# Deformable convolutions on one core: blending weights placed in PSUM, a three-part ring for the dense ones, two tap banks in the two middle segments

### What is the reference?

```python
x = x + relu(batchnorm(deform(gn(x))))                       # L0
y = gn(x)
z = gelu(batchnorm(modulated_deform_conv(y, offset1, mask1)))      # C1
x = x + gelu(batchnorm(modulated_deform_conv(z, offset2, mask2)) + y)  # C2

def bilinear_gather(x, py, px):
    y0, x0 = floor(py), floor(px)
    ly, lx = py - y0, px - x0
    corners = ((y0, x0, (1-ly)*(1-lx)), (y0, x0+1, (1-ly)*lx), (y0+1, x0, ly*(1-lx)), (y0+1, x0+1, ly*lx))
    ...
    acc = acc + (wgt * valid) * take(x, clip(yi)*W + clip(xi))
...
return einsum('bckhw,ock->bohw', samp, weight)
```

### What does the change do?

- The corner weights of gathered tiles (three buffers of 144 columns) move from SBUF into one PSUM bank, W4. OFFC and OFFT share one bank to make room.
- The tent weights of dense tiles (W9) move from SBUF into the PSUM bank OUT[1], as a ring of three half tiles of 162 columns. The product that forms them (now `outer`) is made once per half tile: the first half as before, the second in the dense step before the tile's own, behind the first group of its third unit.
- OUT[1] is also the third tap bank. Half tiles of the two middle segments (pairs 1 and 2, which run beside dense tiles) now use two tap banks; those of the last pair, and the strips, still use three.
- The sides from which gathered tiles form their corner weights get a place of their own (SIDES_G, where W9 was), apart from those of dense tiles.
- Since OFFC and OFFT share a bank, TensorE waits for the readers of the transposed offsets before it convolves, no longer before it transposes. In a step with a half tile, the convolution for the next half tile now stands behind the last three taps (`taps_half(half, 1, 2)`), where it stood ahead of them.
- A dense step no longer waits for `prep_v`, but for `dense_weights` at each half.

```diff
@@ -97,7 +97,6 @@
         IDX = sb("IDX", [128, GBUF, IDXS], u32)
-        W4 = sb("W4", [128, 2, IDXS, CORNERS])
         FMAX = sb("FMAX", [128, IDXS * 2])
@@ -110,7 +109,6 @@
         GT_C2 = SIDE3[:, 0:2 * IDXS].rearrange("p (n two) -> p n two", two=2)
-        WEIGHTS = [W4[:, 0], W4[:, 1], SIDE3[:, 4 * IDXS:8 * IDXS].rearrange("p (n s) -> p n s", s=CORNERS)]
         FLAT = sb("FLAT", [128, IDXS])
@@ -129,7 +127,8 @@
         WOFF = [offset_weights(0, L0), offset_weights(648, C1), offset_weights(7088, C2)]
-        W9 = arena(1620, 648).rearrange("p (q n s) -> p q n s", q=2, n=IDXS)
+        SIDES_G = arena(1620, 6 * IDXS).rearrange("p (n two s) -> p n two s", two=2, s=3)
+        GT_G = arena(1620 + 6 * IDXS, 2 * IDXS).rearrange("p (n two) -> p n two", two=2)
         WIN = [arena(2268 + 1600 * i, 1600).rearrange("p (d f) -> p d f", d=SH) for i in range(2)]
@@ -192,12 +191,15 @@
         BTP = [ps(f"BTP{i}", [128, 512]) for i in range(2)]
-        OFFC = ps("OFFC", [128, 512])
-        OFFT = ps("OFFT", [128, 512])
+        OFF = ps("OFF", [128, 512])
+        OFFC, OFFT = OFF[:, 0:256], OFF[:, 256:512]
+        W4 = ps("W4", [128, 512])
+        WEIGHTS = [W4[:, i * IDXS * CORNERS:(i + 1) * IDXS * CORNERS].rearrange("p (n s) -> p n s", s=CORNERS) for i in range(GBUF)]
         RED = [ps(f"RED{i}", [128, 512]) for i in range(2)]
...
         TAP = BTP + [OUT[1]]
+        W9 = [OUT[1][:, i * 18 * 9:(i + 1) * 18 * 9].rearrange("p (n s) -> p n s", s=9) for i in range(3)]
 
@@ -217,6 +219,7 @@
         win_loaded = [sem(f"win_loaded{i}") for i in range(2)]
+        dense_weights = sem("dense_weights")
         prod = sem("prod")
@@ -573,6 +576,9 @@
 
+        def tap_banks(p):
+            return TAPB if p == PAIRS - 1 else 2
+
         def unit(now, b, kind):
@@ -973,8 +979,18 @@
 
-                def convolve_within(seg, t, q, n, md):
+                def convolve_within(seg, t, q, n, md, masks):
                     pe.wait_ge(seg.z.off_evac, n)
+                    if seg.kind == "s":
+                        pe.wait_ge(seg.z.mask_ready, masks)
+                    else:
+                        pe.wait_ge(seg.z.prep_v, PREP * (n - 1) + 1)
+                    on.convolve_halves(seg, t, q, n, md)
+
+                def convolve_after_tile(seg, t, q, n, md, tile_prep):
+                    pe.wait_ge(seg.z.off_evac, n)
+                    pe.wait_ge(main.prep_v, PREP * (n - 1) + 2)
+                    pe.wait_ge(main.mask_ready, tile_prep[4] + 1)
                     on.convolve_halves(seg, t, q, n, md)
@@ -1008,20 +1024,6 @@
 
-                def turn_within(seg, t, q, n, md, masks):
-                    if masks is None:
-                        pe.wait_ge(seg.z.prep_v, PREP * n)
-                    elif seg.kind == "s":
-                        pe.wait_ge(seg.z.mask_ready, masks)
-                    else:
-                        pe.wait_ge(seg.z.prep_v, PREP * (n - 1) + 1)
-                    on.turn_offsets(seg, t, q, n, md)
-
-                def turn_after_tile(seg, t, q, n, md, tile_prep):
-                    pe.wait_ge(main.prep_v, PREP * (n - 1) + 2)
-                    pe.wait_ge(main.mask_ready, tile_prep[4] + 1)
-                    on.turn_offsets(seg, t, q, n, md)
-
                 def project_images(step, tt):
@@ -1081,10 +1083,11 @@
                         c = 18 * h + 9 * im + k
-                        if c >= TAPB:
-                            pe.wait_ge(weighted1, c + 1 - TAPB)
+                        banks = tap_banks(p)
+                        if c >= banks:
+                            pe.wait_ge(weighted1, c + 1 - banks)
                         row = strip_row(seg, t // 2) + t % 2 * 2 + k // 3 - 1 - BELOW1 - r0
-                        nc.tensor.matmul(TAP[c % TAPB][:, 0:TAPW1], TX1[p][im][:, k, :],
+                        nc.tensor.matmul(TAP[c % banks][:, 0:TAPW1], TX1[p][im][:, k, :],
                                          XT1[p][:, im, row:row + WY1, :].rearrange("p w c -> p (w c)"),
@@ -1145,16 +1148,16 @@
                     on.project_units(step, [tiles[1], halves[0]], 5)
+                    on.taps_half(half, 1, 2)
                     if half.prep:
-                        on.convolve_within(*half.prep)
-                    on.taps_half(half, 1, 2)
+                        on.convolve_after_tile(*half.prep, step.prep)
                     on.turn_unit(step, 2)
...
                     if half.prep:
-                        on.turn_after_tile(*half.prep, step.prep)
+                        on.turn_offsets(*half.prep)
                     on.project_units(step, tiles[3:4], 7)
@@ -1256,15 +1259,15 @@
                             if sprep and b == 1:
-                                on.turn_within(*sprep, masks)
+                                on.turn_offsets(*sprep)
                             if gprep and b == 3:
-                                on.turn_within(*gprep, masks)
+                                on.turn_offsets(*gprep)
                             on.taps_of(now, b, 1)
...
                             if sprep and b == 0:
-                                on.convolve_within(*sprep)
+                                on.convolve_within(*sprep, masks)
                             if gprep and b == 2:
-                                on.convolve_within(*gprep)
+                                on.convolve_within(*gprep, masks)
                             on.taps_of(now, b, 2)
@@ -1716,6 +1719,8 @@
                         dve.wait_ge(prep_v, n0 + 2)
+                        if md:
+                            dve.wait_ge(dense_weights, 2 * md)
                         nc.vector.tensor_scalar(SIDES[:, :, :, 0], Q[:, :, :], -1.0, 0.0, ALU.mult, ALU.max).then_inc(prep_v, 1)
@@ -1729,17 +1734,25 @@
                         dve.wait_ge(prep_v, n0 + 7)
-                        if past(md, 2):
-                            dve.wait_ge(prod, 12 * (md - 1))
-                        nc.vector.tensor_tensor(out=W9[:, q].rearrange("p n (dy dx) -> p n dy dx", dy=3),
-                                                in0=SIDES[:, :, 0, :].unsqueeze(3).to_broadcast([128, IDXS, 3, 3]),
-                                                in1=SIDES[:, :, 1, :].unsqueeze(2).to_broadcast([128, IDXS, 3, 3]),
-                                                op=ALU.mult).then_inc(prep_v, PREP - 7)
+                        on.outer(md, 0)
+                        dve.sem_inc(prep_v, PREP - 7)
+
+                def outer(md, tt):
+                    half = 2 * md + tt
+                    if half > 2:
+                        dve.wait_ge(prod, 6 * (half - 2))
+                    of = slice(18 * tt, 18 * tt + 18)
+                    nc.vector.tensor_tensor(out=W9[half % 3].rearrange("p n (dy dx) -> p n dy dx", dy=3),
+                                            in0=SIDES[:, of, 0, :].unsqueeze(3).to_broadcast([128, 18, 3, 3]),
+                                            in1=SIDES[:, of, 1, :].unsqueeze(2).to_broadcast([128, 18, 3, 3]),
+                                            op=ALU.mult).then_inc(dense_weights, 1)
 
...
                             on.tents(k, seg, t, q, n, md)
+                        if t == 0:
+                            on.outer(md, 1)
                         return
@@ -1757,7 +1770,7 @@
                     z, s = seg.z, seg.s
-                    sides, above = (SIDES_C2, GT_C2) if seg.tiles is REST else (SIDES, GT)
+                    sides, above = (SIDES_C2, GT_C2) if seg.tiles is REST else (SIDES_G, GT_G)
                     prep_v = z.prep_v
@@ -1809,7 +1822,7 @@
                     z, s = seg.z, seg.s
-                    sides = SIDES_C2 if seg.tiles is REST else SIDES
+                    sides = SIDES_C2 if seg.tiles is REST else SIDES_G
                     prep_v = z.prep_v
@@ -2030,7 +2043,7 @@
                         out=PRODS1[p][(6 * half.i + at) % 2][:, :, j * C:(j + 1) * C],
-                        in0=TAP[c % TAPB][:, 0:TAPW1].rearrange("p (w c) -> p w c", w=WY1),
+                        in0=TAP[c % tap_banks(p)][:, 0:TAPW1].rearrange("p (w c) -> p w c", w=WY1),
                         in1=TY1[p][:, (half.t % 2 * 2 + im) * TAPS + k, :].unsqueeze(2).to_broadcast([128, WY1, C]),
@@ -2085,20 +2098,22 @@
                     d, prep = step.i, step.prep
-                    dve.wait_ge(main.prep_v, PREP * step.n)
                     for b in range(UNITS):
...
                             dve.wait_ge(win_loaded[tt], 16 * (d + 1))
+                            dve.wait_ge(dense_weights, 2 * d + tt + 1)
                         win = WIN[tt][:, :, :].rearrange("p y (x c) -> p y x c", c=R2)[:, :, :, im * C:(im + 1) * C]
...
                             for j in range(TPG):
-                                w9 = W9[:, step.q, b * TAPS + TPG * gr + j, :].rearrange("p (dy dx) -> p dy dx", dy=3)
+                                w9 = W9[(2 * d + tt) % 3][:, im * TAPS + TPG * gr + j, :].rearrange("p (dy dx) -> p dy dx", dy=3)
```

(2 more changed lines are left out.)

### What did one profiled run look like?

How to read it: one execution, slowest core, us unless ns; L and a number is a source line. 1 busy time by engine, 2 the same in 40 slices (tenths; PEclk the granted TensorE clock), 3 DMA queues, 4 the chain that set the end, 5 groups by cost and what they waited for, 6 DMA issues and landing times. The chain is left out here.

```text
span 10476.9 us, 123281 instructions
## 1 busy us (share of the span) xinstructions
PE 6655.2 (64%) x46325; PEld 5067.8 (48%) x46325; DVE 4804.0 (46%) x11223; ACT 2159.0 (21%) x3327; POOL 4950.0 (47%) x4909
## 2 busy tenths in 40 slices
PE   7945445434655664666665666767767775786777
PEld 7834334323444543444543444445545554564555
DVE  7834444434444543444553333334444443444444
ACT  1211111111111111111111111123322332332332
POOL 0054554544454444444444455545555554555555
PEclk9967667656777776777776677777878887887887
DMA  4222222222222212222221111122212222221222
GB/s 132 93 67 64 62 62 64 63 68 56 62 62 63 69 55 58 63 61 60 65 64 50 51 49 47 47 63 60 61 51 70 59 61 56 63 61 52 66 55 58
DMA packets 366225, 653.49 MB, mean 62 GB/s; under 512 B 113896, under 2 KB 272488, under 8 KB 357736
## 3 DMA queue, kind: packets, MB, share of 16 engines
q0 software_dynamic: 156672, 321.18, 12.1%
q1 hardware_dynamic: 209000, 324.67, 10.1%
HBM read 599.42 MB, written 46.07 MB: 62 GB/s over the span
## 5 line engine op out<-in xcount | busy, mean ns | idle before, releaser
L842 POOL DMA_INDIRECT G<-table,IDX x4896 | 4935.9, 1008 | 5474.7 <-DVE SUM L1945 3497.1
L2098 DVE TENSOR_TENSOR ARENA<-ARENA 128x288 f32<-128x288 f32 x3744 | 1445.8, 454 | 1206.6 <-remote 903.4
L1064 PE MATMUL RED<-IDENT,ARENA 128*96 128x128 f32 x11232 | 1477.7, 296 | 610.7 <-DVE ARENA L2098 404.8
L1002 PE MATMUL OFFC<-PAD,ARENA 128*54 128x128 f32 (+1 forms) x10944 | 1119.2, 338 | 961.4 <-issue 918.5
L1064 PEld LDWEIGHTS RED<-IDENT,ARENA 128*96 128x96 f32 x11232 | 1371.0, 138 | 710.3 <-issue 685.5
L1404 ACT ACTIVATE SAMP<-RED 96x384 f32<-96x384 f32 x1024 | 498.5, 487 | 4744.4 <-remote 2408.0
L1002 PEld LDWEIGHTS OFFC<-PAD,ARENA 128*54 128x54 f32 (+1 forms) x10944 | 857.0, 155 | 1234.1 <-issue 1188.2
L1209 PE MATMUL BTP<-PAD,ARENA 80*128 x2304 | 841.9, 489 | 514.8 <-issue 374.5
L1209 PEld LDWEIGHTS BTP<-PAD,ARENA 80*128 80x128 f32 x2304 | 432.5, 211 | 689.3 <-issue 616.8
L1218 PE MATMUL RED<-IDENT,ARENA 128*96 128x128 f32 x3840 | 567.2, 301 | 245.8 <-issue 151.8
L1931 DVE TENSOR_TENSOR G<-G,W 128x1152 f32<-128x1152 f32 x476 | 643.2, 1351 | 23.6 <-DMA G<-table,IDX 21.0
(11 more groups left out here) (209 smaller groups left out, 7169.4 us busy)
## 6 DMA issues: line engine op xcount, KB each, us to landing
ARENA<-wtab SPq DMA_DIRECT2D x208, 800.0 KB, 4.2
G<-table,IDX POOLq DMA_INDIRECT x4896
ARENA<-xo SPq DMA_DIRECT2D x96, 720.0 KB
table<-TB SPq DMA_DIRECT2D x64, 384.0 KB
X<-xo SPq DMA_DIRECT2D x64, 360.0 KB
X<-x SPq DMA_DIRECT2D x2, 3200.0 KB, 22.4
out<-X SPq DMA_DIRECT2D x20, 320.0 KB
wtab<-TB SPq DMA_DIRECT2D x16, 384.0 KB
```

The source lines that it names most:

```text
L842: pool.indirect_dma_start(G[:, b, k, :], None, tables[seg.table], bass.IndirectOffsetOnAxis(ap=IDX[:, q, b * TAPS + k:b * TAPS + k + 1], a ...
L1002: last = nc.tensor.matmul(out_, WOFF[s][:, k, cols], in_, start=(k == 0), stop=(k == TAPS - 1 and not strip))
L1064: last = nc.tensor.matmul(RED[b % 2][0:TPG * C, gr * 128:(gr + 1) * 128], PROD[gr][:, sft, :], IDENT[:, :], start=(sft == 0), stop=(sft == ...
L2098: last = nc.vector.tensor_tensor(out=PROD[gr][:, :, j * C:(j + 1) * C].rearrange("p (dy dx) c -> p dy dx c", dy=3), in0=win[:, gr:gr + 3, ...
```

### What were the times without the change?

| what | value |
|---|---|
| time before, median of 3 (lowest to highest) | 10519.2 us (10517.72 to 10536.6) |
| the profiled execution, its own time / its span | 10478.8 us / 10476.9 us |
| granted TensorE clock over the span | 0.752 of full speed |
| PE busy | 6655.2 us (64%), 46325 matmuls |
| DVE busy | 4804.0 us (46%) |
| ACT busy | 2159.0 us (21%) |
| POOL busy | 4950.0 us (47%), nearly all of it indirect DMAs |
| DMA | 653.49 MB, 62 GB/s |

### What was expected?

It took the stage as cycles of one gather burst and a remainder, with TensorE short of instructions. Terms of -50 us, -50 us and +25 us summed to about -75 us: 10445 us, range 10350 to 10540.

### What happened to the run time?

Change in run time: +1.9%.

The kernel after took 10710.7 us (median of 8, 10680.2 to 10738.5) where the kernel before took 10518.5 us (median of 8 on the same chip): ratio 1.0187, 95% interval 1.0168 to 1.0206. It is slower by 1.9%; forecast was 10445 us. Its profiled execution has a span of 10670.6 us.

The account below looks back on a forecast made before the run.

Parts of the forecast that it names:

- The excess of 61 ns an indirect DMA goes, and a third of it is won on the path, -50 us.: Indirect DMAs of gather bursts: half the excess goes, 150 us of GpSimd, a third counted on the path: -50 us.
- The convolution moved behind the last taps gives back 13 x 4 us, -50 us.: Half-tile steps: behind the taps, 13 convolutions no longer hold back VectorE's last sum and GpSimd's last unit: -50 us.
- Two tap banks cost 16 x 6 x 0.25 us, +25 us.: Half tiles with two tap banks: each group's third tap waits for its predecessors' weighting, about 0.25 us: +25 us.
- TensorE is short of instructions.: At the offset convolution, 3740 to 5600 us: TensorE sat idle 274 us with nothing to wait for, 210 times.
- The other side: Two-bank coupling and denser DMA bursts starve TensorE: nothing gained, 10615 us; chance 0.17 for slower by over 0.2%.
- a coupling by two tap banks: Two-bank ring couples TensorE to VectorE's 1.36 us scaling every group; with denser bursts, +1 us x 96 groups.

Follow-up runs that it names:

- the dense part alone: Kernel before with dense weights in a PSUM ring of three half tiles, two tap banks in the middle segments, gathered tiles' sides apart: 10234.4 us, ratio 1.0021.

### Why was the prediction wrong?

**The main cause.** The change made the kernel 1.9% slower, and the corner weights in PSUM do it: with them alone (and the offset banks shared, as they need) the kernel took 10488 us against 10209 us, ratio 1.0256, while the dense part alone had 1.0021 and the shared bank with the moved convolution alone 0.9988. What it does begins at the start of each burst of 36 indirect DMAs. VectorE's scaling had two SBUF inputs and stretched the burst's first DMAs to 1.3 and 1.5 us; with its weights in PSUM they take 0.95 us, and the fourth DMA begins 1 us sooner. Within a burst TensorE's results reach the others late, and in the cycle compared here the last of them came 3.6 us after GpSimd's last DMA. TensorE's chain for the gathered tile (sums turned, projected) runs against this. Before, it was mostly through in time; after, in the cycle at 1279 us ScalarE got the projection 28.2 us after its start, so mask, weights and dense tile waited, 70 matmuls in place of 122 ran during the burst and the rest followed it. Over the span VectorE's wait for the mask rose from 481 to 1369 us and TensorE's for the dense products from 405 to 1115 us. These sums show where the delay went, not what it cost: in C1's first stage, of gathered and dense tiles, the wait for the mask was 190 us with the shared bank alone and 463 us with the corner weights alone, and the stage grew by only 33 us.

**How far this is shown.** That the corner weights' place does it is shown by the variants. How it does it is shown in part. C1 (the second convolution) has three stages: gathered and dense tiles; then mostly half tiles beside gathered and dense ones; then, in the last pair, half tiles beside gathered ones. In the two stages with half tiles a dose shows it for the corner weights alone: with the weights still in PSUM, and GpSimd held up by fills so that a burst's fourth DMA began 4.8 us (in the last pair 5.3 us) after the first fill, those stages took 4550 us, against 4820 us without the fills and 4567 us with weights in SBUF. What went with the time there are ScalarE's waits of over 12 us for TensorE's samples, counted in the traces: 41 with weights in SBUF, 68 with the corner weights in PSUM, 31 with the fills. A placement cost that is there whenever the burst starts does not show in a pair: with every burst begun one sum later, the kernel with PSUM corner weights had the ratio 1.0187 (1.0156 to 1.0219) and the one with SBUF weights 1.0229 (1.0189 to 1.0269).

For the whole change the dose did not bring the time back: with the same fills it took 10471.5 us, without them 10469.4 us on the same chip. The last pair gained 85 us and was then as short as with weights in SBUF (1114 against 1113 us), the middle stage gained 28 us, the first lost 117 us. So in the middle stage the mechanism isn't shown for the whole change. There the dense part takes a share once the burst is held up: 3596 us with it, 3458 us without.

In the first stage it isn't shown at all. There a step of one gathered and one dense tile took 70.5 to 73.0 us in the mean over the stage (without its first step) in eight traces, and 75.3 to 76.3 us in three: the kernel after on the chip of the first comparison (76.1 us, but 71.2 us on another), and the two kernels with fills. What picks the form there stays open, and so does what in the chip delays TensorE's results during a burst.

**"The excess of 61 ns an indirect DMA goes, and a third of it is won on the path, -50 us."** The reading of the cause was right and its size too small, as half of the excess was to go and 50 of the 61 ns went: the mean fell from 1008 to 958 ns, 245 us of GpSimd over the span, where 150 were forecast. The step to the path failed, in its sign: a third of the gain was counted as time won, and with the corner weights alone in PSUM the kernel took 2.6% more. GpSimd waited 446 us longer for VectorE's sums. The prediction took the cycle for a burst plus a fixed remainder, and that it isn't: in the cycle compared here 70 matmuls in place of 122 ran inside the earlier, denser burst, and the remainder grew from 33 to 39 us. The Trainium skill says in "SBUF — State Buffer", section "Who interferes with whom", that a VectorE instruction with two SBUF inputs contends with a GpSimd instruction that reads SBUF. An indirect DMA here takes its indices from SBUF (IDX), and the trace agrees, with 1.30 and 1.54 us beside the scaling from SBUF and 0.94 us with the weights in PSUM.

**"The convolution moved behind the last taps gives back 13 x 4 us, -50 us."** This step failed: with the bank shared and the convolution moved, and nothing else, the ratio was 0.9988 (0.9957 to 1.0018). The 13 convolutions ahead of the last taps took 19.4 us each in the mean, all within a burst. Behind the taps, with only the bank shared besides, they still stood within a burst and took 18.0 us. In the kernel after they took 2.4 us, and no time was won by it either.

**"Two tap banks cost 16 x 6 x 0.25 us, +25 us."** About right by itself: the whole dense part alone had 1.0021 (0.9994 to 1.0049), and its C1 was 16 us longer. It doesn't add up with the rest, though: beside corner weights in PSUM no cost of it shows with the early burst (ratio 1.0244 with it, 1.0256 without, on two chips), and 126 us with the burst held up by fills (10471.5 against 10345.9 us).

**"TensorE is short of instructions."** This reading was wrong. The gaps at the offset convolution with nothing to wait for fell from 918 us over the span to 59 us, in a kernel that was slower. So they were no cost that a change could win back by itself. That they are a sign of late results, and that in the kernel after the same delay shows as waits of ScalarE, VectorE and TensorE for one another, is our reading of the traces.

**The other side.** The prediction had denser bursts that hinder TensorE more, at 10615 us, beside a coupling by two tap banks. The first half of that is what came, at 10711 us, and was held too unlikely and too cheap; the coupling alone cost no more than half a per cent.

### What carries over to other kernels?

- When a faster engine issues DMAs in bursts, ask what the other engines must finish in the burst's first microseconds. With GpSimd 1 us sooner at the burst's start, a step with a half tile in the last pair took 71.9 us in place of 66.4 us, and in the burst looked at ScalarE waited 19.2 us for a sample of TensorE's.
- A gap with no cause, and a wait for something remote, at a TensorE line is read with the events of its semaphores and the time of the next DMA pause, before it is priced as the line's own.
- Count a gain off the critical path as zero until the rows show who waits for that engine: here GpSimd waited 3497 us for VectorE's sums (of 5475 us idle), and VectorE waited 21 us for what GpSimd gathers.
- A sum of waits that grew isn't yet a price. VectorE's wait for the mask was 1016 us with the corner weights in PSUM and 1084 us with the burst held up on top, and the second kernel was the faster one, with the ratio 1.0116 against 1.0256.

### What did the runs show of the hardware?

- In the stage of gathered and dense tiles TensorE's results come late only within a burst of indirect DMAs: each matmul that raises a semaphore set against the next recorded rise of it (some rises are missing, so the large values are upper bounds), the mean is 0.0 us outside of a burst, before and after, and 4 to 25 us between 5 and 25 us into one. In a burst's first 5 us it was 0.0 us before and about 2 us after.
- The time differs between chips: the kernel before took 10518 us on one and 10209 to 10242 us on three others, and the same change had the ratio 1.0187 on the first and 1.0244 on another. Whether the race between bursts and TensorE's chain makes this difference is not shown.
- VectorE's operations took as long with an operand in PSUM as from SBUF: the scaling of 1152 elements 1.346 against 1.351 us, the dense product of 288 elements 0.451 against 0.454 us.
